# Row block 0 of the weights in three pieces, dummies that read a constant, and logits copied apart

## The chip, the cores and the metric

The kernel runs on one core of one Trainium2 chip. The metric is the device time of one execution in microseconds (us).

## The reference

Two layers with residuals over a sequence x of 1024 tokens (32 x 32) with 512 features:

```python
# layer 0: dense, plus a mixture of 8 experts of rank 16, top 2, chosen per token
base   = x @ W0.T
logits = x @ Wr.T + 5.0 * one_hot(language_id)
gates  = softmax over the top 2 of logits, 0 elsewhere
x      = x + base + 2.0 * einsum((x @ A_e) * gates_e, B_e)
# layer 1: dense, plus a low-rank term (rank 32) chosen by the labeler of the token
x      = x + x @ W1.T + 0.5 * (x @ A1[labeler]) @ B1.T
```

All tensors are float32.

## The kernel before

**The plan.** The two layers are multiplied out first. "Left" is I + W0, "right" is I + W1 with the labelers' A1 beside it (672 columns), and their product mn = left x right serves both layers at once. Every factor of a product is split into a high half (rounded to fp32r) and a low half (the rest), and each product is high x high, high x low and low x high. ScalarE makes the high halves (`hi`, line 238), VectorE the low ones (`lo`, line 323), and TensorE multiplies (`mm`, line 484).

**The row blocks.** The contraction of 512 rows is cut into 4 row blocks of 128 (k = 0 to 3). A row block of the weights, `lr_raw[:, k]`, has 1184 columns: 512 of left (blocks j = 0 to 3 of 128) and 672 of right (part a: columns 0 to 383, part b: 384 to 671, in different PSUM banks). The identity is added on the fly by VectorE to one block of left and one of right (`add_eye`, line 329). SyncE issues all transfers on one queue. Row block 0 comes in two pieces: `first_in` (part b of right and left blocks 2 and 3, 272 KB) and `rest_in` (left blocks 0 and 1 and part a, 320 KB). Row block 1 is issued behind them, row block 2 after `rest_in`, row block 3 after row block 1, and then B0, x and the rest.

**The start of TensorE.** It waits for VectorE's memset of `zeros` (line 331), runs seven dummy matmuls of 512 columns and one of 128 on it, and then the 24 products of row block 0 (lines 560 to 585) in an order written out by hand, with a wait ahead of each group. Each row block after it has 24 more, and row block 3 finishes mn bank by bank.

**The middle.** TensorE multiplies b0 by right (`cd`), then `narrow(t)` for 8 tiles of 128 tokens: x by the 296 narrow columns (160 labeler, 128 expert, 8 logit columns). ScalarE copies each result of 296 columns from PSUM to `hb` (`h_out`, line 284). After four tiles VectorE finds the top two, gates the expert columns (`top_two`, `gate`, lines 389 to 422), TensorE transposes them (`transpose_hg`, line 516), ScalarE and VectorE split them (`hgT_half`). The second half of the tokens follows, and between them VectorE picks the labeler's columns (`pick_labeler`), whose result `low_x3` TensorE transposes (line 529).

**The end.** `wide(n)` multiplies x by mn for 9 output blocks, `experts_out` and `labelers_out` add to them, ScalarE and VectorE copy them out alternately, and SyncE stores them.

Of the kernel before, what the change touches and what calls it, by code (L numbers as in the profile page):

```python
# [12 lines left out]
P = 128  # L13
# [5 lines left out]
def build(nc, x, ids, lr, b0, aw, b1, out):  # L19
# [33 lines left out]
    with ExitStack() as ctx:  # L53
        def sb(name, shape, dt=F32):
            return ctx.enter_context(nc.sbuf_tensor(name, shape, dt))

        def sem(name):
            return ctx.enter_context(nc.semaphore(name))
# [26 lines left out]
        warm = sb("warm", [P, 1])  # L85
        zeros = sb("zeros", [P, P // 2])

# [23 lines left out]

        NEAR = 2 * P
        FAR = D - NEAR
        part_a, part_b = slice(0, CUT), slice(CUT, RW)
        narrow_cols = slice(D, D + NW)
        low_x_cols, hg_cols, logit_cols = slice(0, LR), slice(LR, LR + ER), slice(LR + ER, NW)

        def r_raw(k, s=slice(0, RW)):
            base = NEAR if k == 0 else D
            return lr_raw[:, k, base + s.start:base + s.stop]  # L120
# [3 lines left out]

        l0_near, l0_far = lr_raw[:, 0, 0:NEAR], lr_raw[:, 0, NEAR + RW:D + RW]


        def far(k):
            return range(2, 4) if k < 2 else range(0, 2)
# [15 lines left out]

        first_in, rest_in = sem("first_in"), sem("rest_in")
        lr_in = [sem(f"lr_in{k}") for k in range(K)]
        b0_in, aw_in, ids_in, b1_in = sem("b0_in"), sem("aw_in"), sem("ids_in"), sem("b1_in")
        x_in = [[sem(f"x_in{c}{k}") for k in range(K)] for c in range(CH)]

        iota_set, ident_set, zeros_set = sem("iota_set"), sem("ident_set"), sem("zeros_set")
        hot_set, masks_ready, top_exp_set, warmed = sem("hot_set"), sem("masks_ready"), sem("top_exp_set"), sem("warmed")

        l0_far_hi_ok, l0_near_hi_ok, l0_lo_ok = sem("l0_far_hi_ok"), sem("l0_near_hi_ok"), sem("l0_lo_ok")
        r0_a_hi_ok, r0_b_hi_ok = sem("r0_a_hi_ok"), sem("r0_b_hi_ok")
# [6 lines left out]
        b1_hi_ok, b1_lo_ok = sem("b1_hi_ok"), sem("b1_lo_ok")  # L162
        eye_ok = sem("eye_ok")
# [4 lines left out]
        h_done, hb_ok = sem("h_done"), sem("hb_ok")  # L168
        logits_ok, top_val_ok, top_idx_ok, gap_ok = sem("logits_ok"), sem("top_val_ok"), sem("top_idx_ok"), sem("gap_ok")
# [16 lines left out]
        def blk(j):  # L186
            return slice(j * P, (j + 1) * P)
# [12 lines left out]
        @block.sync  # L200
        def _(sp):
            sp.dma_start(lr_raw[:, 0, NEAR + CUT:], lr[:, 0, NEAR + CUT:]).then_inc(first_in, 16)
            sp.dma_start(lr_raw[:, 0, 0:NEAR + CUT], lr[:, 0, 0:NEAR + CUT]).then_inc(rest_in, 16)

            sp.dma_start(lr_raw[:, 1, :], lr[:, 1, :]).then_inc(lr_in[1], 16)
            sp.wait_ge(rest_in, 16)
            sp.dma_start(lr_raw[:, 2, :], lr[:, 2, :]).then_inc(lr_in[2], 16)
            sp.wait_ge(lr_in[1], 16)
            sp.dma_start(lr_raw[:, 3, :], lr[:, 3, :]).then_inc(lr_in[3], 16)
            sp.dma_start(b0_raw[:, :, :], b0).then_inc(b0_in, 16)  # L210
            sp.wait_ge(lr_in[2], 16)
# [24 lines left out]
        def _(act):  # L236
            def hi(out_, in_, ok):
                act.activation(out_, in_, ACT.Copy).then_inc(ok, 1)  # L238
# [3 lines left out]

            act.wait_ge(first_in, 16)
            for i, j in enumerate(far(0)):
                hi(l_hi[:, 0, blk(j)], l0_far[:, blk(i)], l0_far_hi_ok)
            act.wait_ge(rest_in, 16)
            hi(l_hi[:, 0, blk(1)], l0_near[:, blk(1)], l0_near_hi_ok)
            act.wait_ge(eye_ok, 1)
            hi(l_hi[:, 0, blk(0)], l0_near[:, blk(0)], l0_near_hi_ok)
            hi(r_hi[:, 0, part_a], r_raw(0, part_a), r0_a_hi_ok)  # L250
            for k in range(1, K):
                act.wait_ge(lr_in[k], 16)
                hi(l_hi[:, k, pair(far(k))], l_raw(k, pair(far(k))), l_far_hi_ok)
                act.wait_ge(eye_ok, k + 1)
                hi(r_hi[:, k, 0:RW], r_raw(k), r_hi_ok)
                hi(l_hi[:, k, pair(near(k))], l_raw(k, pair(near(k))), l_near_hi_ok)
# [25 lines left out]
            def h_out(t):  # L282
                act.wait_ge(h_done, t + 1)
                act.activation(hb[:, t, :], h_bank(t)[:, 0:NW], ACT.Copy).then_inc(hb_ok, 1)  # L284

# [35 lines left out]
        def _(dve):  # L321
# [3 lines left out]
            def add_eye(k):  # L325
                dve.wait_ge(lr_in[k] if k > 0 else rest_in, 16)
                blocks = lr_raw[:, k, 0:(D + RW) // P * P].rearrange("p (b c) -> p b c", c=P)
                both = blocks[:, 0:3:2, :] if k == 0 else blocks[:, k:k + K + 1:K, :]
                dve.tensor_tensor(both, both, ident[:, :].unsqueeze(1).to_broadcast([P, 2, P]), ALU.add).then_inc(eye_ok, 1)

            dve.memset(zeros[:, :], 0.0).then_inc(zeros_set, 1)  # L331
            dve.wait_ge(first_in, 16)
            dve.tensor_copy(r_hi[:, 0, part_b], r_raw(0, part_b)).then_inc(r0_b_hi_ok, 1)  # L333
            dve.wait_ge(r0_b_hi_ok, 1)
            lo(r_lo[:, 0, part_b], r_raw(0, part_b), r_hi[:, 0, part_b], r0_b_lo_ok)
            dve.wait_ge(ident_set, 2)
            add_eye(0)
            dve.wait_ge(l0_far_hi_ok, 2)
            lo(l_lo[:, 0, pair(far(0))], l0_far, l_hi[:, 0, pair(far(0))], l0_lo_ok)
            dve.wait_ge(l0_near_hi_ok, 2)  # L340
            lo(l_lo[:, 0, pair(near(0))], l0_near, l_hi[:, 0, pair(near(0))], l0_lo_ok)
            dve.wait_ge(r0_a_hi_ok, 1)
# [58 lines left out]
            def gate(c):  # L401
# [80 lines left out]
        def _(pe):  # L482
# [84 lines left out]
            for n, j in enumerate((1, 0)):
                pe.wait_ge(l0_near_hi_ok, n + 1)
                high_high(part_b, b_bank(j), j, 0, start=True)
                high_low(part_b, b_bank(j), j, 0)  # L570
            pe.wait_ge(l0_lo_ok, 1)
            for j in far(0):
                low_high(part_b, b_bank(j), j, 0)
# [3 lines left out]
            for j in far(0):
                low_high(part_a, a_bank(j), j, 0)
            pe.wait_ge(l0_lo_ok, 2)
            for j in near(0):  # L580
                low_high(part_b, b_bank(j), j, 0)
                low_high(part_a, a_bank(j), j, 0)
# [135 lines left out]
```

## Time and profile before

| what | us |
|---|---|
| median of 3 runs | 74.2 (73.95 to 74.34) |
| profiled execution | 74.63 |
| its span, first to last instruction | 72.6 |
| TensorE busy | 69.1 |
| VectorE busy | 41.3 |
| ScalarE busy | 26.0 |
| GpSimd busy | 0.8 |

Rows of the timeline read: start in us, duration in us, engine, line, operation, output <- input, shapes, count; in brackets the idle time before it and what ended that. PE is TensorE's matmul, PEld its weight load, DVE VectorE, ACT ScalarE, POOL GpSimd, SPq SyncE's queue. A row with a count over one merges neighbours.

### The profile page before, as it was taken

The numbers are of one execution on the slowest core, as the hardware profiler recorded it, in microseconds if no ns is written. First come the engines' busy times: TensorE is split into PE (matmuls) and PEld (weight loads), VectorE is DVE, ScalarE is ACT, GpSimd is POOL, SyncE is SP. The second block draws the span as 40 slices with busy tenths as digits, with TensorE's granted clock in tenths as the row PEclk, the third lists the DMA queues.
The fourth block names the chain that finished last, engine by engine and source line by source line (L and its number), as shares of the span: only waits on it lengthen the run. The fifth ranks groups of instructions, "written<-read, shape, count | busy, mean of one in ns | idle before, by whom it ended". The sixth has DMA issues, their size and how long they took to land.

```text
span 72.6 us, 1053 instructions
## 1 busy us (share of the span) xinstructions
PE 69.1 (95%) x400; PEld 62.2 (86%) x400; DVE 41.3 (57%) x109; ACT 26.0 (36%) x56; POOL 0.8 (1%) x8
## 2 busy tenths in 40 slices
PE   4999999999999999999999999999999999999960
PEld 1379999999999999999998988888888887889940
DVE  0096865999999800099209899946159960303200
ACT  5277545996896223232252100005050000305020
POOL 4000000000000000000000000000000000000000
PEclk9999999999999999999999999999999999999999
DMA  0898799998100000000000000000009600000942
GB/s 2 281 395 266 248 271 352 376 376 308 34 0 0 0 0 0 0 5 9 0 0 0 0 0 0 0 0 0 0 0 335 243 9 0 0 0 0 351 155 72
DMA packets 3716, 7.42 MB, mean 102 GB/s; under 512 B 544, under 2 KB 800, under 8 KB 3712
## 3 DMA queue, kind: packets, MB, share of 16 engines
q1 hardware_dynamic: 3712, 7.37, 29.3%
q8 instruction: 3, 0.05, 0.3%
q14 instruction: 1, 0.01, 0.0%
HBM read 5.27 MB, written 2.10 MB: 101 GB/s over the span
## 4 chain that ended last, share of the span: by engine, by line
PE 95%; ACT 1%; issue 0%; DVE 0%
PE ps L484 93%; PE ps L516 1%; PE ps L529 1%; ACT xy L301 1%; DVE zeros L331 0%
## 5 line engine op out<-in xcount | busy, mean ns | idle before, releaser
L484 PE MATMUL ps<-x_hi,mn_hi 128*128 128x512 f32 (+1 forms) x36 | 13.5, 375 | 0.0
L484 PE MATMUL ps<-x_hi,mn_lo 128*128 128x512 f32 (+1 forms) x36 | 13.2, 367 | 0.0
L484 PE MATMUL ps<-x_lo,mn_hi 128*128 128x512 f32 (+1 forms) x36 | 13.2, 366 | 0.0
L484 PE MATMUL ps<-mn_lo,x_hi 128*128 128x296 f32 x32 | 9.5, 298 | 0.0
L484 PE MATMUL ps<-mn_hi,x_lo 128*128 128x296 f32 x32 | 9.5, 298 | 0.0
L484 PE MATMUL ps<-mn_hi,x_hi 128*128 128x296 f32 x32 | 9.5, 298 | 0.0
L484 PE MATMUL ps<-r_hi,l_hi 128*128 128x288 f32 (+1 forms) x32 | 7.9, 338 | 0.0
L484 PEld LDWEIGHTS ps<-x_hi,mn_lo 128*128 128x128 f32 x36 | 6.8, 188 | 1.2
L484 PE MATMUL ps<-r_lo,l_hi 128*128 128x288 f32 (+1 forms) x32 | 7.7, 334 | 0.0
L484 PEld LDWEIGHTS ps<-x_lo,mn_hi 128*128 128x128 f32 x36 | 6.8, 189 | 1.0
L484 PEld LDWEIGHTS ps<-x_hi,mn_hi 128*128 128x128 f32 x36 | 6.8, 188 | 1.0
L238 ACT ACTIVATE lowT<-ps 96x512 fp32r<-96x512 f32 x2 | 1.2, 594 | 16.8 <-PE ps L529 16.8
L484 PE MATMUL ps<-r_hi,l_lo 128*128 128x288 f32 (+1 forms) x32 | 7.0, 321 | 0.0
L484 PE MATMUL ps<-hgT_hi,cd 128*128 128x512 f32 (+1 forms) x18 | 6.5, 368 | 0.0
L284 ACT ACTIVATE hb<-ps 128x296 f32<-128x296 f32 x8 | 3.3, 418 | 8.6 <-PE ps L484 8.5
L484 PEld LDWEIGHTS ps<-r_hi,l_hi 128*128 128x128 f32 x32 | 5.9, 205 | 0.4 <-DVE r_hi L333 0.4
L484 PEld LDWEIGHTS ps<-mn_hi,x_hi 128*128 128x128 f32 x32 | 6.0, 189 | 0.0
L484 PEld LDWEIGHTS ps<-mn_hi,x_lo 128*128 128x128 f32 x32 | 6.0, 189 | 0.0
L484 PEld LDWEIGHTS ps<-mn_lo,x_hi 128*128 128x128 f32 x32 | 6.0, 189 | 0.0
L460 DVE COPY xy<-ps 128x512 f32<-128x512 f32 (+1 forms) x4 | 2.4, 622 | 6.3 <-PE ps L484 6.3
L484 PEld LDWEIGHTS ps<-r_lo,l_hi 128*128 128x128 f32 x32 | 5.9, 205 | 0.0
L301 ACT ACTIVATE xy<-ps 128x512 f32<-128x512 f32 (+1 forms) x5 | 2.6, 553 | 9.3 <-PE ps L484 9.3
(77 smaller groups left out, 108.2 us busy)
## 6 DMA issues: line engine op xcount, KB each, us to landing
xy<-in_x SPq DMA_DIRECT2D x8, 256.0 KB, 5.4
out<-xy SPq DMA_DIRECT2D x7, 256.0 KB, 2.4
lr_raw<-in_lr SPq DMA_DIRECT2D x3, 592.0 KB, 4.2
lr_raw<-in_lr SPq DMA_DIRECT2D x1, 320.0 KB, 3.3
lr_raw<-in_lr SPq DMA_DIRECT2D x1, 272.0 KB, 2.9
aw_raw<-in_aw SPq DMA_DIRECT2D x1, 272.0 KB, 5.6
b_raw<-in_b SPq DMA_DIRECT2D x1, 256.0 KB, 5.9
out<-xy SPq DMA_DIRECT2D x2, 128.0 KB, 1.7
```

Of the source, the lines that this page charges most:

```text
L238: act.activation(out_, in_, ACT.Copy).then_inc(ok, 1)
L284: act.activation(hb[:, t, :], h_bank(t)[:, 0:NW], ACT.Copy).then_inc(hb_ok, 1)
L301: act.activation(xy[:, o, s], acc(n), ACT.Copy).then_inc(out_ok[n], 1)
L460: dve.tensor_copy(xy[:, o, s], acc(n)).then_inc(out_ok[n], 1)
L484: return nc.tensor.matmul(to, stationary, moving, start=start, stop=stop)
L516: last = nc.tensor.transpose(bank[4 + c][:, blk(i)], hb[:, t, hg_cols], ident[:, :])
L529: last = nc.tensor.transpose(bank[4][0:3 * R1, blk(i)], low_x3[:, t, :, :].rearrange("p h r -> p (h r)"), ident[:, :])
```

## The change

Three edits. Row block 0 is laid out and fetched in three pieces: part b of right with left block 2, left blocks 3, 1 and 0, and part a. Each left block gets semaphores of its own, the additions of the identity to left and right are two instructions, and TensorE's products of row block 0 are reordered. The dummies read the framework's constant bfloat16 1.0, and `zeros`, its memset and the wait go. `h_out` copies the 8 logit columns first and the other 288 after, `top_two` waits for the first copy alone, and the gating for both.

```diff
-            sp.dma_start(lr_raw[:, 0, NEAR + CUT:], lr[:, 0, NEAR + CUT:]).then_inc(first_in, 16)
-            sp.dma_start(lr_raw[:, 0, 0:NEAR + CUT], lr[:, 0, 0:NEAR + CUT]).then_inc(rest_in, 16)
+            sp.dma_start(lr_raw[:, 0, piece_b], lr[:, 0, piece_b]).then_inc(b_in, 16)
+            sp.dma_start(lr_raw[:, 0, piece_l], lr[:, 0, piece_l]).then_inc(l_in, 16)
+            sp.dma_start(lr_raw[:, 0, piece_a], lr[:, 0, piece_a]).then_inc(a_in, 16)
 
             sp.dma_start(lr_raw[:, 1, :], lr[:, 1, :]).then_inc(lr_in[1], 16)
-            sp.wait_ge(rest_in, 16)
+            sp.wait_ge(a_in, 16)
...
-            act.wait_ge(first_in, 16)
-            for i, j in enumerate(far(0)):
-                hi(l_hi[:, 0, blk(j)], l0_far[:, blk(i)], l0_far_hi_ok)
-            act.wait_ge(rest_in, 16)
-            hi(l_hi[:, 0, blk(1)], l0_near[:, blk(1)], l0_near_hi_ok)
-            act.wait_ge(eye_ok, 1)
-            hi(l_hi[:, 0, blk(0)], l0_near[:, blk(0)], l0_near_hi_ok)
+            act.wait_ge(b_in, 16)
+            hi(l_hi[:, 0, blk(2)], l0_raw(2), l0_hi_ok[2])
+            act.wait_ge(l_in, 16)
+            hi(l_hi[:, 0, blk(3)], l0_raw(3), l0_hi_ok[3])
+            hi(l_hi[:, 0, blk(1)], l0_raw(1), l0_hi_ok[1])
+            act.wait_ge(l0_eye_ok, 1)
+            hi(l_hi[:, 0, blk(0)], l0_raw(0), l0_hi_ok[0])
+            act.wait_ge(r0_eye_ok, 1)
             hi(r_hi[:, 0, part_a], r_raw(0, part_a), r0_a_hi_ok)
...
                 act.wait_ge(h_done, t + 1)
-                act.activation(hb[:, t, :], h_bank(t)[:, 0:NW], ACT.Copy).then_inc(hb_ok, 1)
+                act.activation(hb[:, t, logit_cols], h_bank(t)[:, logit_cols], ACT.Copy).then_inc(logit_cols_ok, 1)
+                act.activation(hb[:, t, 0:logit_cols.start], h_bank(t)[:, 0:logit_cols.start], ACT.Copy).then_inc(hb_ok, 1)
...
-            dve.memset(zeros[:, :], 0.0).then_inc(zeros_set, 1)
-            dve.wait_ge(first_in, 16)
+            dve.wait_ge(b_in, 16)
             dve.tensor_copy(r_hi[:, 0, part_b], r_raw(0, part_b)).then_inc(r0_b_hi_ok, 1)
+            l0_lo(2)
             dve.wait_ge(r0_b_hi_ok, 1)
             lo(r_lo[:, 0, part_b], r_raw(0, part_b), r_hi[:, 0, part_b], r0_b_lo_ok)
             dve.wait_ge(ident_set, 2)
-            add_eye(0)
-            dve.wait_ge(l0_far_hi_ok, 2)
-            lo(l_lo[:, 0, pair(far(0))], l0_far, l_hi[:, 0, pair(far(0))], l0_lo_ok)
-            dve.wait_ge(l0_near_hi_ok, 2)
-            lo(l_lo[:, 0, pair(near(0))], l0_near, l_hi[:, 0, pair(near(0))], l0_lo_ok)
+            dve.wait_ge(l_in, 16)
+            add_eye_0(l0_raw(0), l0_eye_ok)
+            dve.wait_ge(a_in, 16)
+            add_eye_0(r_raw(0, slice(0, P)), r0_eye_ok)
+            for j in (3, 1, 0):
+                l0_lo(j)
...
-                dve.wait_ge(hb_ok, (c + 1) * TPC)
+                dve.wait_ge(logit_cols_ok, (c + 1) * TPC)
...
+                dve.wait_ge(hb_ok, (c + 1) * TPC)
                 dve.tensor_tensor(hb[:, s, hg_cols].rearrange("p j (e r) -> p j e r", e=E),
...
-            pe.wait_ge(zeros_set, 1)
-            z = zeros[:, :].bitcast(mybir.dt.bfloat16)
+            ones = nc.const_aps.tensor(1.0, [P, P], mybir.dt.bfloat16)
             for _ in range(WARMUPS):
-                mm(bank[7].rearrange("p (j t) -> p j t", j=TPC), z, z.unsqueeze(1).to_broadcast([P, TPC, P]), start=True, stop=True)
-
+                mm(bank[7].rearrange("p (j t) -> p j t", j=TPC), ones, ones.unsqueeze(1).to_broadcast([P, TPC, P]), start=True, stop=True)
...
             pe.wait_ge(r0_b_hi_ok, 1)
+            pe.wait_ge(l0_hi_ok[2], 1)
+            high_high(part_b, b_bank(2), 2, 0, start=True)
+            pe.wait_ge(l0_lo_ok[2], 1)
+            low_high(part_b, b_bank(2), 2, 0)
+            for j in (3, 1):
+                pe.wait_ge(l0_hi_ok[j], 1)
                 high_high(part_b, b_bank(j), j, 0, start=True)
             pe.wait_ge(r0_b_lo_ok, 1)
-            for j in far(0):
+            for j in (2, 3, 1):
                 high_low(part_b, b_bank(j), j, 0)
+            pe.wait_ge(l0_hi_ok[0], 1)
+            high_high(part_b, b_bank(0), 0, 0, start=True)
+            high_low(part_b, b_bank(0), 0, 0)
             pe.wait_ge(r0_a_hi_ok, 1)
-            for j in range(K):
+            for j in (2, 3, 1, 0):
                 high_high(part_a, a_bank(j), j, 0, start=True)
```

`l0_lo(j)` waits for the high half of left block j and makes its low half; `add_eye_0` adds the identity to one block of 128 columns.

## Rows read from the trace of the kernel before

**Rows 1.** The page: TensorE's busy time, and the last chain by engine.

```profile
PE 69.1 (95%) x400; PEld 62.2 (86%) x400; DVE 41.3 (57%) x109; ACT 26.0 (36%) x56; POOL 0.8 (1%) x8
...
PE 95%; ACT 1%; issue 0%; DVE 0%
```

**Rows 2.** The last chain in order of time: start, duration, what.

```profile
0.99 35.89 PE ps L484 x224
...
70.14 0.38 ACT xy L301
```

**Rows 3.** Timeline of all engines, 0 to 14 us.

```profile
0.31 0.10 POOL L711 MEMSET const-bfloat16-1.0<- 128x1 bf16 x1
...
0.74 0.38 SPq L202 DMA_DIRECT2D lr_raw<-in_lr  x1
0.82 0.11 DVE L331 MEMSET zeros<- 128x64 f32 x1 [0.82 <-PEq L711]
...
0.99 3.27 PE L484 MATMUL ps<-zeros 128*128 128x512 bf16 x8 [0.99 <-DVE zeros L331]
...
1.18 0.42 SPq L203 DMA_DIRECT2D lr_raw<-in_lr  x1
...
3.65 0.51 ACT L238 ACTIVATE l_hi<-lr_raw 128x128 fp32r<-128x128 f32 x2 [1.43 <-DMA lr_raw<-in_lr]
3.65 0.31 DVE L333 CAST r_hi<-lr_raw 128x288 fp32r<-128x288 f32 x1 [2.72 <-DMA lr_raw<-in_lr]
4.00 0.46 DVE L323 TENSOR_TENSOR r_lo<-lr_raw,r_hi 128x288 fp32r<-128x288 f32 x1
4.08 0.50 PEld L484 LDWEIGHTS ps<-r_hi,l_hi 128*128 128x128 f32 x2 [0.40 <-DVE r_hi L333]
...
4.46 0.31 ACT L238 ACTIVATE l_hi<-lr_raw 128x128 fp32r<-128x128 f32 x1 [0.30 <-DMA lr_raw<-in_lr]
...
5.87 0.42 ACT L238 ACTIVATE l_hi<-lr_raw 128x256 fp32r<-128x256 f32 x1 [0.16 <-DMA lr_raw<-in_lr]
...
6.68 0.77 ACT L238 ACTIVATE r_hi<-lr_raw 128x672 fp32r<-128x672 f32 x1 [0.39 <-DVE lr_raw L329]
...
8.93 1.39 PE L484 MATMUL ps<-r_hi,l_hi 128*128 128x384 f32 x8
```

**Rows 4.** Timeline of TensorE's matmuls, 5.6 to 6.6 us.

```profile
6.16 0.42 PE L484 MATMUL ps<-r_hi,l_lo 128*128 128x288 f32 x1
...
6.40 0.31 PE L484 MATMUL ps<-r_hi,l_lo 128*128 128x288 f32 x1
6.55 0.51 PE L484 MATMUL ps<-r_hi,l_hi 128*128 128x384 f32 x2
```

**Rows 5.** The page, transfers: size, and us from issue to landing.

```profile
lr_raw<-in_lr SPq DMA_DIRECT2D x1, 272.0 KB, 2.9
```

**Rows 6.** Windows: busy by engine, granted clock, DMA share, GB/s.

```profile
3.00:3.25 0.25, 0.25 (x2) 0.15 (x1) 0.00 (x0) 0.00 (x0) 0.00 (x0) 1.00 1.03 402
```

**Rows 7.** Tile lr_raw, VectorE's low halves: ns minimum, median, maximum.

```profile
L323 DVE TENSOR_TENSOR l_lo<-lr_raw,l_hi x5: 417/685/686, 4.9 to 13.6; 128x512 fp32r<-128x512 f32 x3, 128x256 fp32r<-128x256 f32 x2
```

**Rows 8.** Timelines around the last logits copy and the low-rank transpose.

```profile
33.53 0.69 DVE L420 TENSOR_TENSOR hb<-hb,gates 128x512 f32<-128x512 f32 x1
...
36.71 0.60 PE L516 MATMUL ps<-ident,hb 128*128 128x128 f32 x4
36.91 0.42 ACT L284 ACTIVATE hb<-ps 128x296 f32<-128x296 f32 x1 [1.22 <-PE ps L484]
...
37.35 0.60 ACT L238 ACTIVATE hgT_hi<-ps 128x512 fp32r<-128x512 f32 x1
...
47.68 0.36 DVE L450 COPY low_x<-low 128x384 f32<-128x384 f32 x1
...
48.22 0.57 PEld L529 LDWEIGHTS ps<-ident,low_x 128*96 128x96 f32 x4
```

**Rows 9.** Line 241, ScalarE's one-column exponential: ns.

```profile
L241 ACT ACTIVATE warm<-top_exp x1: 202/202/202, 2.0 to 2.0; 128x1 f32<-128x1 f32 x1
```

More of the change, by code:

```diff
@@ L85, in build @@
         warm = sb("warm", [P, 1])
-        zeros = sb("zeros", [P, P // 2])
         hb = sb("hb", [P, TILES, NW])
@@ L110, in build @@
         bank = [ps[:, n, :] for n in range(8)]
-        NEAR = 2 * P
-        FAR = D - NEAR
         part_a, part_b = slice(0, CUT), slice(CUT, RW)
@@ L116, in build @@
         low_x_cols, hg_cols, logit_cols = slice(0, LR), slice(LR, LR + ER), slice(LR + ER, NW)
+        piece_b, piece_l, piece_a = slice(CUT, RW + P), slice(RW + P, RW + D), slice(0, CUT)
+        l0_place = {2: 0, 3: 1, 1: 2, 0: 3}
         def r_raw(k, s=slice(0, RW)):
-            base = NEAR if k == 0 else D
+            base = 0 if k == 0 else D
             return lr_raw[:, k, base + s.start:base + s.stop]
@@ L123, in l_raw, with l0_raw @@
             return lr_raw[:, k, s]
-        l0_near, l0_far = lr_raw[:, 0, 0:NEAR], lr_raw[:, 0, NEAR + RW:D + RW]
+        def l0_raw(j):
+            return lr_raw[:, 0, RW + l0_place[j] * P:RW + (l0_place[j] + 1) * P]
         def far(k):
@@ L144, in h_bank @@
             return bank[(7, 5, 6)[t % 3]]
-        first_in, rest_in = sem("first_in"), sem("rest_in")
+        b_in, l_in, a_in = sem("b_in"), sem("l_in"), sem("a_in")
         lr_in = [sem(f"lr_in{k}") for k in range(K)]
@@ L149, in build @@
         x_in = [[sem(f"x_in{c}{k}") for k in range(K)] for c in range(CH)]
-        iota_set, ident_set, zeros_set = sem("iota_set"), sem("ident_set"), sem("zeros_set")
+        iota_set, ident_set = sem("iota_set"), sem("ident_set")
         hot_set, masks_ready, top_exp_set, warmed = sem("hot_set"), sem("masks_ready"), sem("top_exp_set"), sem("warmed")
-        l0_far_hi_ok, l0_near_hi_ok, l0_lo_ok = sem("l0_far_hi_ok"), sem("l0_near_hi_ok"), sem("l0_lo_ok")
+        l0_hi_ok, l0_lo_ok = [sem(f"l0_hi_ok{j}") for j in range(K)], [sem(f"l0_lo_ok{j}") for j in range(K)]
         r0_a_hi_ok, r0_b_hi_ok = sem("r0_a_hi_ok"), sem("r0_b_hi_ok")
@@ L162, in build @@
         b1_hi_ok, b1_lo_ok = sem("b1_hi_ok"), sem("b1_lo_ok")
-        eye_ok = sem("eye_ok")
+        l0_eye_ok, r0_eye_ok, eye_ok = sem("l0_eye_ok"), sem("r0_eye_ok"), sem("eye_ok")
         a_done, b_done = sem("a_done"), sem("b_done")
@@ L166, in build @@
         cd_hi_ok, cd_lo_ok = sem("cd_hi_ok"), sem("cd_lo_ok")
-        h_done, hb_ok = sem("h_done"), sem("hb_ok")
+        h_done, logit_cols_ok, hb_ok = sem("h_done"), sem("logit_cols_ok"), sem("hb_ok")
         logits_ok, top_val_ok, top_idx_ok, gap_ok = sem("logits_ok"), sem("top_val_ok"), sem("top_idx_ok"), sem("gap_ok")
@@ L253, in _ @@
                 hi(l_hi[:, k, pair(far(k))], l_raw(k, pair(far(k))), l_far_hi_ok)
-                act.wait_ge(eye_ok, k + 1)
+                act.wait_ge(eye_ok, k)
                 hi(r_hi[:, k, 0:RW], r_raw(k), r_hi_ok)
@@ L325, in add_eye, with add_eye_0, l0_lo @@
             def add_eye(k):
-                dve.wait_ge(lr_in[k] if k > 0 else rest_in, 16)
+                dve.wait_ge(lr_in[k], 16)
                 blocks = lr_raw[:, k, 0:(D + RW) // P * P].rearrange("p (b c) -> p b c", c=P)
-                both = blocks[:, 0:3:2, :] if k == 0 else blocks[:, k:k + K + 1:K, :]
+                both = blocks[:, k:k + K + 1:K, :]
                 dve.tensor_tensor(both, both, ident[:, :].unsqueeze(1).to_broadcast([P, 2, P]), ALU.add).then_inc(eye_ok, 1)
-            dve.memset(zeros[:, :], 0.0).then_inc(zeros_set, 1)
-            dve.wait_ge(first_in, 16)
+            def add_eye_0(block, ok):
+                dve.tensor_tensor(block, block, ident[:, :], ALU.add).then_inc(ok, 1)
+            def l0_lo(j):
+                dve.wait_ge(l0_hi_ok[j], 1)
+                lo(l_lo[:, 0, blk(j)], l0_raw(j), l_hi[:, 0, blk(j)], l0_lo_ok[j])
+            dve.wait_ge(b_in, 16)
             dve.tensor_copy(r_hi[:, 0, part_b], r_raw(0, part_b)).then_inc(r0_b_hi_ok, 1)
+            l0_lo(2)
             dve.wait_ge(r0_b_hi_ok, 1)
@@ L549, in labelers_out @@
                 mm(acc(n), b1_stack[:, blk(o)], lowT[:, c, cols], stop=True).then_inc(wide_done, 1)
-            pe.wait_ge(zeros_set, 1)
-            z = zeros[:, :].bitcast(mybir.dt.bfloat16)
+            ones = nc.const_aps.tensor(1.0, [P, P], mybir.dt.bfloat16)
             for _ in range(WARMUPS):
-                mm(bank[7].rearrange("p (j t) -> p j t", j=TPC), z, z.unsqueeze(1).to_broadcast([P, TPC, P]), start=True, stop=True)
+                mm(bank[7].rearrange("p (j t) -> p j t", j=TPC), ones, ones.unsqueeze(1).to_broadcast([P, TPC, P]), start=True, stop=True)
             for _ in range(SHORT_WARMUPS):
-                mm(bank[7][:, 0:P], z, z, start=True, stop=True)
+                mm(bank[7][:, 0:P], ones, ones, start=True, stop=True)
             pe.wait_ge(r0_b_hi_ok, 1)
-            for n, j in enumerate(far(0)):
-                pe.wait_ge(l0_far_hi_ok, n + 1)
+            pe.wait_ge(l0_hi_ok[2], 1)
[4 more added lines that the diff above has]
+                pe.wait_ge(l0_hi_ok[j], 1)
                 high_high(part_b, b_bank(j), j, 0, start=True)
             pe.wait_ge(r0_b_lo_ok, 1)
-            for j in far(0):
+            for j in (2, 3, 1):
                 high_low(part_b, b_bank(j), j, 0)
[L567 to L573, printed above, removed]
+            pe.wait_ge(l0_hi_ok[0], 1)
+            high_high(part_b, b_bank(0), 0, 0, start=True)
+            high_low(part_b, b_bank(0), 0, 0)
             pe.wait_ge(r0_a_hi_ok, 1)
-            for j in range(K):
+            for j in (2, 3, 1, 0):
                 high_high(part_a, a_bank(j), j, 0, start=True)
[L577 to L580, printed above, removed]
+            low_high(part_a, a_bank(2), 2, 0)
+            for j in (3, 1, 0):
+                pe.wait_ge(l0_lo_ok[j], 1)
                 low_high(part_b, b_bank(j), j, 0)
@@ L699 @@
     lr = np.concatenate([left, right], 2)
-    lr[:, 0] = np.concatenate([left[:, 0, :2 * P], right[:, 0], left[:, 0, 2 * P:]], 1)
+    blocks = [left[:, 0, j * P:(j + 1) * P] for j in (2, 3, 1, 0)]
+    lr[:, 0] = np.concatenate([right[:, 0], *blocks], 1)
     b1 = np.asarray(inputs["L1_cond_lora_B_w"]).T
```

## The prediction

> **What bounds the kernel now.** I read the page first: TensorE is busy for 95% of the span, and the chain of waits that ends last runs through it for 95% as well [rows 1]. The chain in order of time says the same in another way: TensorE's matmuls start at 0.99 us and run with nothing between them until ScalarE's last copy at 70.14 us [rows 2]. Such a kernel gets shorter in two ways only: its first real product starts earlier, or a column of it costs less. So I went to the first 7 us of the timeline.
>
> There, four things are to be seen. The eight dummy matmuls start at 0.99, after VectorE's memset of the zeros at 0.82 [rows 3]. The first piece of the weights lands at 3.65: both ScalarE and VectorE wait for it until then. VectorE's cast takes 0.31, to 3.96, and TensorE's first real weight load follows at 4.08, 0.12 later. That 0.12 I use for every hand-over to TensorE. The dummies are seven of 512 columns and one of 128. The third thing is their rate: products of 288 columns start 0.24 apart (6.16, 6.40), which is 1.2 GHz, and the one at 6.40 has the next 0.15 behind it (6.55), so the clock rose to 2.4 GHz at about 6.42 [rows 4]. The granted clock reads 1.00 in a window before that as well [rows 6], so the level has to be read from the starts. Before the rise the engine had worked without a pause since 0.99. At 1.2 GHz the dummies need (7 x 512 + 128) / 1.2 = 3.09 us and stop taking columns at 4.08: just when the real products are ready. The fourth: between 4.1 and 6.4 each microsecond does only half of what it would do later, so **a microsecond won there is worth 0.5 us at the end**, unless the rise moves too.
>
> **The change part by part.**
>
> *Dummies from a constant.* The constant bfloat16 1.0 is written by GpSimd at 0.31 in any case, ahead of the barrier after which the queues begin their own work (SyncE's first transfer at 0.74) [rows 3]. TensorE then waits for no memset. Its first matmul falls between 0.74 (with SyncE) and 0.99 (no gain). I take 0.80, close to VectorE's own first instruction at 0.82, since TensorE passes the same barrier: 0.19 earlier. They then end at 0.80 + 3.09 = 3.89. Columns and count stay. The constant is read with step zero, which no row shows; I take no cost for it, and dummies 5% slower (0.15) would give back what the earlier landing wins. VectorE loses a memset of 0.11 that nothing else was behind.
>
> *Three pieces instead of two.* The first was 272 KB, now it is (672 + 128 - 384) x 4 B x 128 = 208 KB, so 64 KB less are ahead of the first product. While it came, the queue moved 402 GB/s [rows 6]: 65.5 thousand bytes / 402 GB/s = 0.16 us, so it lands at 3.49. Bounds: 0 if the landing of 2.9 us [rows 5] is all fixed, 0.68 if it were all in proportion to bytes (2.9 x 64 / 272). The measured rate is the nearest row. The second piece before, 320 KB, landed 0.81 after the first (4.46 against 3.65), which is 404 GB/s, so the bytes set it and not a fixed cost. The two pieces of 192 KB then follow at 0.49 each: 3.98 and 4.47. The whole row block lands when it did. SyncE issues one transfer more, one such step being 0.44 (0.74 to 1.18) [rows 3]; row block 1 is thus issued about 0.45 later, at 2.1. It landed at 5.87, 1.41 after the second piece, and the first piece spent 2.9 - 272 x 1.024 / 402 = 2.2 on other things than its bytes; 2.1 + 2.2 + 1.41 = 5.7, so it lands at 5.87 still, or 0.45 later if every issue counts. Row block 2 waits for the last piece and is issued at 4.47 as before. Behind row block 1 the high half of right began at 6.68 and took 0.77, and its products began at 8.93 [rows 3]: over 1.4 are spare.
>
> The Trainium skill (DMA: Bandwidth & Descriptors, Bandwidth) speaks against cutting transfers up: "Batch DMAs to ≥1 MiB for ≥75% of peak". This case's trace does not follow it for transfers queued one behind another: 320 KB behind 272 KB moved at 404 GB/s. What it would do here is the rival of the late pieces below.
>
> *The order of the first products.* With 3.49 as the start: the cast ends at 3.80, TensorE's weight load is at 3.92, when the dummies have ended (3.89). So the real products begin 0.16 earlier. ScalarE's high half of a block takes 0.31 alone (at 4.46), two take 0.51, so one starts 0.20 to 0.22 behind the other and 0.09 lie under it. Block 2's ends at 3.80. VectorE's low half of one block is new: 256 columns took 0.42 and 512 took 0.69 [rows 7], so 128 take 0.28; it starts at 3.86 and ends at 4.14. TensorE does high by high of block 2 (0.24, to 4.16 from 3.92) and then waits for that low half until 4.14 + 0.12 = 4.26. That is the added wait: 0.10 with TensorE idle, all later products queued behind it. These then wait no further: block 3 lands at 3.98, its high half is there at 4.29 + 0.12 = 4.41, and the engine comes at 4.50; block 1's at 4.51 + 0.12 = 4.63 against 4.74; VectorE's low half of part b, now behind the low half of block 2, at 4.64 + 0.12 = 4.76 against 4.98. The two additions, 0.28 each, end near 4.95 and 5.2; block 0 is there at 5.45 against 5.70, part a, whose 384 columns take some 0.53 on ScalarE (between 256 in 0.42 and 672 in 0.77), at 5.25 + 0.53 + 0.12 = 5.90 against 6.18. VectorE's columns are the same in more instructions, so it reaches the addition for row block 1 at about 6.5 instead of 6.2, inside the 1.4 spare. So of 0.16 remain 0.16 - 0.10 = **0.06 us at 1.2 GHz**.
>
> *The clock.* If it rises at 6.42 as before, 0.06 us at half speed is a gain of 0.03 us. If it rises 0.19 earlier, with the dummies, it gives another 0.19 / 2 = 0.10. No row tells which; I take the middle of 0.03 and 0.13, **0.08 us**.
>
> *Logits copied apart.* Each of eight copies from PSUM (0.42) becomes one of 8 columns and one of 288. The nearest row for the small one is ScalarE's one-column exponential, 0.20 alone [rows 9]; behind one another, 0.09 of it may lie under the next, so 0.11 to 0.20 each. Ahead of the last copy ScalarE waited 1.22 us for TensorE [rows 8] and the tiles are alike, so the copies have that much room. VectorE's routing of the first half starts some 0.2 earlier, but its last step ended at 33.53 + 0.69 = 34.22 and TensorE transposes at 36.71: nobody waited. The place that counts is the last copy [rows 8]: it starts at 36.91, and the high half of the transposed gates behind it at 37.35, released by the transposes. It now starts at 36.91 + 0.11 + 0.41 - 0.09 = 37.34 at best and 37.52 at worst. From it hangs VectorE's longest unbroken chain, down to the copy that ends at 47.68 + 0.36 = 48.04; TensorE loads it at 48.22, and 0.06 is spare after the hand-over of 0.12. Cost: 0 to 0.17 - 0.06 = 0.11. I take 0: the pitch of ScalarE's pair at 3.65 is the nearest row, and the load itself lies under a matmul for 0.22 more (0.57 for four loads). The new wait of the gating for the rest of the copy is over long before it is asked for (the routing of the first half reaches that step at 33.53, some 2.7 after its own start).
>
> **Sum.** 0.08 + 0 of gain. The profiled execution took 74.63 us with a span of 72.6 and 2.0 around it; it would take 74.55, with a span of 72.5. It lies 0.43 above the median of the runs, 74.2; carried over, the forecast is **74.1 us**.
>
> **The rivals.**
>
> *The clock rises much earlier (17%).* Dummies that start earlier, or what they hold, could shift the rise by more than 0.19. For it: the rise is the only thing that a kernel without a gap has to give. Against it: no row shows it move, and the three times before lie within 0.39. Row blocks 1 and on have their data in time for up to 1.4 us of it. At 5.0 in place of 6.42 it gives 1.42 / 2 = 0.71: 74.1 - 0.6 = 73.5; it is measurable from 0.6 us on. The ceiling is 1.2 (rise before the first product, 2.5 / 2). The Trainium skill (TensorE: Matmul & The Clock Gate, part 1) says that the same kernel changes its clock after a different number of slow matmuls from run to run; the trace has one execution and can't show it, and the spread of 0.39 speaks for little of it.
>
> *The clock rises later (11%), the slower side.* Before the rise TensorE had no pause; now it gets short ones, at about 3.9 and of 0.10 at 4.16, where block 2's low half is awaited. If they put the rise off, each microsecond costs 0.5. From 0.2 later the gain is gone, from 0.95 later the kernel is measurably slower; 1.2 later gives 74.1 + 0.6 = 74.7. Against it: 0.1 in 5.6 us is little.
>
> *The pieces come late, or the copies cost (13%).* Taking 0.81 from piece to piece whatever its size, as between the two before, block 3 lands at 4.30 and TensorE waits 0.23 more. Of 0.06 gained become 0.17 lost, 0.09 at the end: 74.3. The last copy's 0.11 ends at 74.2 as well. If the first piece lands no earlier, the change doesn't do what it says, and it ends at 74.3.
>
> **How the numbers follow.** The forecast, 74.1, has 59%. About 0.5% (0.37 us) is what a measurement here tells from no change. Both the forecast and the third rival (13%) are within it. Of the early rise nearly all is faster, of the late rise nearly all slower; I leave a little for the spread of 0.39 in the times: faster 0.18, same 0.70, slower 0.12. For the range I take the forecast's bounds, 74.0 to 74.3, and go out to the halves of the two clock cases that lie nearest: 73.6 to 74.5.
>
> **What would show it.** Right: dummies at 0.80, the first piece at 3.49, the first real load at 3.92, a pause of about 0.1 for block 2's low half, the rise at 6.2 to 6.4, TensorE at the load of the three-fold low rank with no pause. Wrong: a landing of the second piece after 4.1, a rise outside 6.0 to 6.8, or a pause near 48.

## The result, and the profile after

The changed kernel takes 74.99 us (median of 6 runs, 74.63 to 75.26) against 74.19 of the kernel before (6 runs, 73.95 to 74.76): ratio 1.0102, interval 1.0072 to 1.0132. It is **slower by 1.0%**, where 74.1 was forecast and 73.6 to 74.5 was the range. All ratios here and below leave out executions more than 1.5% above the fastest of their kernel, which are seven of 13 in e7, seven of 12 in e9, four of 12 in e12, three of 12 in e8 and at most three of any other.

The two profiled executions both took 74.63, with spans of 72.6 and 72.8. Of the changed kernel it is the shortest of six (the other spans are 73.0 to 73.5), of the kernel before it is one 0.44 above the median. So a trace shows where the time of its own execution goes, and the runs show how much the change costs.

The timeline of the changed kernel, 0 to 14 us, with the rows that answer to [rows 3]:

```profile
0.77 3.25 PE L498 MATMUL ps<-const-bfloat16-1.0 128*128 128x512 bf16 x8 [0.77 <-PEq L723]
...
3.15 0.31 DVE L344 CAST r_hi<-lr_raw 128x288 fp32r<-128x288 f32 x1 [3.15 <-DMA lr_raw<-in_lr]
...
3.65 0.51 ACT L241 ACTIVATE l_hi<-lr_raw 128x128 fp32r<-128x128 f32 x2 [0.18 <-DMA lr_raw<-in_lr]
...
3.79 0.59 PE L498 MATMUL ps<-r_hi,l_hi 128*128 128x288 f32 x1
...
4.17 0.44 PE L498 MATMUL ps<-r_hi,l_lo 128*128 128x288 f32 x1
...
5.20 0.29 DVE L337 TENSOR_TENSOR lr_raw<-lr_raw,ident 128x128 f32<-128x128 f32 x1 [0.85 <-DMA lr_raw<-in_lr]
...
6.10 0.65 PEld L498 LDWEIGHTS ps<-r_hi,l_hi 128*128 128x128 f32 x4 [0.16 <-ACT r_hi L241]
...
6.86 0.42 DVE L334 TENSOR_TENSOR lr_raw<-lr_raw,ident 128x256 f32<-128x256 f32 x1 [0.22 <-DMA lr_raw<-in_lr]
...
12.74 0.42 ACT L241 ACTIVATE l_hi<-lr_raw 128x256 fp32r<-128x256 f32 x1 [1.64 <-DMA lr_raw<-in_lr]
```

The start does what the change was made for: dummies from 0.77, first piece at 3.15 (3.65 before), second at 3.65, first product at 3.79 (4.11 before). Then it turns. The third piece completes row block 0 at 5.20, where it was complete at 4.46; TensorE's weight load waits 0.16 for part a; row block 1 lands at 6.86 instead of 5.87, and row block 3 at 12.74, where the timeline of the kernel before has

```profile
11.60 0.42 ACT L238 ACTIVATE l_hi<-lr_raw 128x256 fp32r<-128x256 f32 x1 [1.62 <-DMA lr_raw<-in_lr]
```

The chain that ended last, in order of time (start, us, what), no longer runs on TensorE alone as in [rows 2]. It comes from SyncE's issues through the transfers and VectorE, and meets TensorE at 20 us:

```profile
1.65 0.42 SPq L206
...
2.11 4.73 DMA lr_raw<-in_lr
...
6.86 5.86 DMA lr_raw<-in_lr
...
12.74 0.44 DVE lr_raw L334
...
16.06 2.41 DVE x_lo L328 x4
18.46 1.48 DVE mn_lo L328 x3
...
20.08 16.97 PE ps L498 x120
```

The wait itself, in TensorE's timeline: its last product of mn started at 19.62 and is 0.13 long by its neighbours, so it stood for 0.33 us until VectorE's second low half of mn was there.

```profile
20.08 0.41 PE L498 MATMUL ps<-r_hi,b_hi 128*128 128x384 f32 x1 [0.17 <-DVE mn_lo L328]
```

VectorE's low halves of mn began at 19.02 here and at 17.88 in the kernel before: 1.14 later, the same 1.14 by which row block 3 landed later (12.74 - 11.60). The first row is of the changed kernel, the second of the kernel before:

```profile
19.02 3.40 DVE L328 TENSOR_TENSOR mn_lo<-ps,mn_hi 128x384 fp32r<-128x384 f32 x8
```

```profile
17.88 2.58 DVE L323 TENSOR_TENSOR mn_lo<-ps,mn_hi 128x384 fp32r<-128x384 f32 x6
```

This is the account of two traces. The experiments below show that such a landing of row block 3, and such a wait near 20 us, are also found in kernels that lose nothing.

Why is the third piece late? Windows of both kernels; the last two columns are the busy share of the transfer engines and GB/s. Before:

```profile
3.25:3.50 0.25, 0.25 (x2) 0.00 (x0) 0.00 (x0) 0.00 (x0) 0.00 (x0) 1.00 1.10 430
3.50:3.75 0.25, 0.25 (x2) 0.15 (x1) 0.10 (x1) 0.10 (x1) 0.00 (x0) 1.00 0.97 358
3.75:4.00 0.25, 0.25 (x2) 0.00 (x0) 0.22 (x2) 0.25 (x2) 0.00 (x0) 1.00 1.12 448
4.00:4.25 0.25, 0.25 (x3) 0.17 (x2) 0.25 (x1) 0.16 (x1) 0.00 (x0) 1.00 1.17 484
```

After:

```profile
3.25:3.50 0.25, 0.25 (x2) 0.15 (x1) 0.22 (x2) 0.21 (x1) 0.00 (x0) 1.00 0.62 148
3.50:3.75 0.25, 0.25 (x2) 0.04 (x1) 0.25 (x2) 0.10 (x1) 0.00 (x0) 1.00 1.06 270
3.75:4.00 0.25, 0.25 (x3) 0.25 (x2) 0.25 (x2) 0.25 (x2) 0.00 (x0) 1.00 1.23 299
4.00:4.25 0.25, 0.25 (x3) 0.25 (x3) 0.25 (x2) 0.15 (x1) 0.00 (x0) 1.00 0.72 94
```

From 3.25 to 4.25 the engines moved 203 GB/s (mean of the four) instead of 430, although the third piece had been issued at 1.65 and row block 1 at 2.11. Some 230 KB were not moved in that microsecond, somewhat more than the third piece has. The busy share fell far less, from 1.09 to 0.91 in the mean: the transfer engines did not mostly stand idle, their packets took longer for the bytes that they moved.

### The profile page after: what moved, and what is told of

Read it like the earlier page. It is cut to its first block, busy times and chain, and to the rows that moved or that the text cites. A ratio compares the mean times of both kernels' runs of the same rounds, so it can differ in the third digit from the quotient of the medians.

```text
span 72.8 us, 1066 instructions
## 1 busy us (share of the span) xinstructions
PE 69.3 (95%) x400; PEld 62.2 (85%) x400; DVE 41.3 (57%) x111; ACT 26.2 (36%) x64; POOL 0.8 (1%) x8
## 4 chain that ended last, share of the span: by engine, by line
PE 69%; DMA 15%; DVE 8%; SPq 2%; ACT 2%; issue 1%
PE ps L498 67%; DMA lr_raw<-in_lr 15%; DVE x_lo L328 3%; DVE mn_lo L328 2%; PE ps L530 1%; PE ps L543 1%; ACT r_hi L241 1%; DVE l_lo L328 1%; DVE b_lo L328 1%; DVE lr_raw L334 1%; SPq L206 1%; SPq L205 1%; ACT xy L306 1%; SPq L204 1%; DVE r_lo L328 0%
## 5 line engine op out<-in xcount | busy, mean ns | idle before, releaser
L498 PEld LDWEIGHTS ps<-r_hi,l_lo 128*128 128x128 f32 x32 | 5.5, 192 | 0.0
```

Of the source, the lines that this page charges most:

```text
L498: return nc.tensor.matmul(to, stationary, moving, start=start, stop=stop)
```

## The experiments

Theories. **A**: three short transfers in a row leave the transfer engines short of work, row block 0 is complete late, and from there all row blocks are. **Clock**: the dummies or the constant let the clock rise later. **Copies**: the split logits copies. **Order**: the new order of products and its waits.

In the quoted expectations of e1 to e4 theory 1 is A, theory 2 the clock and theory 3 the copies; later B is the order and C that small pieces cost whoever issues them. In e6 and e12, A1 says that the harm goes by the chain of issues, and A2 that the bytes come late whatever is queued; in e10 the two names stand for what its own expectation says. Every ratio is against the kernel before. First each part of the change by itself.

**e1**, the constant alone:

```diff
-            pe.wait_ge(zeros_set, 1)
-            z = zeros[:, :].bitcast(mybir.dt.bfloat16)
+            z = nc.const_aps.tensor(1.0, [P, P], mybir.dt.bfloat16)
```

> The kernel before, with the dummies on the constant alone. Theory 1, late transfers (the changed kernel loses because row blocks 1 to 3 land about 1.1 us later and VectorE, behind them, makes TensorE wait at the products of B0): transfers are as before, so no wait at 20 us, and the dummies starting at 0.77 let the clock rise somewhat earlier: 73.9 to 74.2. Theory 2, the clock or the constant (the dummies are what costs, with the clock rising later in most executions): 74.8 or more.

Ratio 1.000, 0.9974 to 1.0026. The dummies start at 0.77 and end earlier, and the data that the first product needs comes about when it came: 3.58. The constant costs nothing, and so "clock" falls as the cause of the loss; nor is there a gain from the dummies alone.

**e2**, the logits alone:

```diff
-                act.activation(hb[:, t, :], h_bank(t)[:, 0:NW], ACT.Copy).then_inc(hb_ok, 1)
+                act.activation(hb[:, t, logit_cols], h_bank(t)[:, logit_cols], ACT.Copy).then_inc(logit_cols_ok, 1)
+                act.activation(hb[:, t, 0:logit_cols.start], h_bank(t)[:, 0:logit_cols.start], ACT.Copy).then_inc(hb_ok, 1)
```

> The kernel before, with the logits copied apart alone. Theory 1, late transfers: 74.2, within 0.1. Theory 3, the split copies (VectorE's chain behind the last copy starts later and TensorE waits for the low rank near 48 us): 74.3 to 74.6.

Ratio 0.9968, 0.9939 to 0.9997: no loss, and at best a trace of a gain, which no wait in its trace explains. "Copies" falls.

**e3**, the three pieces and the new order without the other two (zeros memset and waited for, one copy of 296 columns):

> The changed kernel with zeros for the dummies and one logits copy, so only the three pieces and the new order of products stand against the kernel before. Theory 1, late transfers: the whole loss or a little more, 75.0 to 75.2, with row block 3 landing about 1 us after 11.60 and TensorE waiting for VectorE near 20 us. Theory 2, the clock or the constant: 74.1 to 74.3.

Ratio 1.0130, 1.0092 to 1.0168: the whole loss. Row block 0 complete at 5.40, row block 3 at 12.90. The expected wait near 20 us missed: in this trace TensorE stands there for 0.07 only (20.10 to 20.30 for a product of 0.13).

**e4**, one more transfer ahead of row block 1, nearly without bytes:

```diff
+            sp.dma_start(ids_sb[:, :, :], ids).then_inc(ids_in, 16)
             sp.dma_start(lr_raw[:, 1, :], lr[:, 1, :]).then_inc(lr_in[1], 16)
```

> The kernel before, with the 8 KB transfer of the ids moved ahead of row block 1: one more issue (0.45 us of SyncE) and almost no bytes, and the pieces of row block 0 as before. Theory 1a, the late landings come from the additional issue and the slot in the queue: row block 1 lands at 6.3 or later instead of 5.87, row block 3 about 0.5 to 1 us later, and the time rises to 74.4 to 75.0. Theory 1b, they come from the smaller pieces themselves (rows of 1.5 KB, one more piece with its own landing): row block 1 at 5.9, the time 74.2.

Ratio 1.0034, 1.0002 to 1.0067: one more transfer costs about a third of the loss by this estimate, and by its interval anything from nothing to two thirds. Row block 0 stays complete at 4.37. Row block 1 lands at 7.08, but this tells nothing: it does so in e1 as well (7.03), where its issue isn't moved. The rate falls here too, only later: from 3.75 to 4.75 the engines moved 233 GB/s, against 357 (e1), 400 (e2) and 432 (before), though the third transfer has 8 KB. So 1a, the issue and its slot in the queue, is not ruled out as a part of the harm.

Then the pieces.

**e5**, part b with left block 2 first, everything else in one transfer of 384 KB:

```diff
-            sp.dma_start(lr_raw[:, 0, piece_l], lr[:, 0, piece_l]).then_inc(l_in, 16)
-            sp.dma_start(lr_raw[:, 0, piece_a], lr[:, 0, piece_a]).then_inc(a_in, 16)
+            sp.dma_start(lr_raw[:, 0, piece_la], lr[:, 0, piece_la]).then_inc(l_in, 16)
```

> The changed kernel with row block 0 laid out as part b and left block 2 (208 KB), then everything else (384 KB) in one transfer, so two transfers in place of three; order of products, constant and logits as changed. Theory A, the queue runs dry (pieces of 192 KB are moved as fast as SyncE issues the next, so the transfer engines stand still between them and all later row blocks are late): the last of row block 0 lands at 4.3 to 4.5 instead of 5.20, row block 3 before 12.6, and the time is 73.9 to 74.3. Theory B, the order of products or the small first rows are at fault: it stays at 74.9 or more.

Ratio 1.0017, 0.9978 to 1.0056: with the changed order, constant and copies, but two transfers, most or all of the loss is gone. Row block 0 is complete at 4.60, a little later than expected. The part on row block 3 missed: it landed at 12.90 in this execution, and TensorE stood 0.65 near 20 us, twice as long as in the changed kernel.

**e8**, the first two pieces in one transfer of 400 KB and part a behind it:

```diff
-            sp.dma_start(lr_raw[:, 0, piece_b], lr[:, 0, piece_b]).then_inc(b_in, 16)
-            sp.dma_start(lr_raw[:, 0, piece_l], lr[:, 0, piece_l]).then_inc(l_in, 16)
+            sp.dma_start(lr_raw[:, 0, CUT:], lr[:, 0, CUT:]).then_inc(b_in, 16)
```

> The changed kernel with its first two pieces in one transfer of 400 KB and part a, 192 KB, behind it. Theory A (pieces shorter than an issue step let the queue run dry): the big one covers the issues behind it, part a lands at 4.4 to 4.5, row block 3 below 12.6; the first products start at 4.1 to 4.3, so the time is 74.2 to 74.5. Theory C, a small last piece is late by itself: part a lands after 5 and the time is 75.0 or more.

Ratio 0.9995, 0.9964 to 1.0027. Complete at 4.73, later than expected but before 5; a short last piece is not late by itself if the one ahead of it is long. The first product came at 4.70, not at the 4.1 to 4.3 expected.

**e7**, part a issued on ScalarE's queue:

```diff
+            act.dma_start(lr_raw[:, 0, piece_a], lr[:, 0, piece_a]).then_inc(a_in, 16)
             act.wait_ge(top_exp_set, 1)
```

> The changed kernel with part a fetched from ScalarE's queue at the start, beside SyncE's. Theory A (SyncE's issue rate is what leaves the engines idle): three pieces stay, no gap in what the transfer engines move between 3.2 and 4.7, the last of row block 0 by 4.6, and the time 73.8 to 74.4. Theory C, three small pieces cost whoever issues them: 74.8 or more. Part a shares the engines with the first piece, so that one may land 0.1 to 0.4 later.

Ratio 0.9995, 0.9961 to 1.0028, but it rests on six executions, so it says less than the others. In its trace the first piece, which now shares the engines, lands at 4.30, part a at 4.46 and the left blocks last, so row block 0 is complete at 4.78, later than the 4.6 expected. The rate from 3.25 to 4.25 is 419 GB/s: the same three pieces on two queues leave no hole.

**e9**, the one that decides about the order: the kernel before, with its order and its waits, and the second piece cut in two. The waits for that piece (not shown) ask for both of its transfers.

```diff
-            sp.dma_start(lr_raw[:, 0, 0:NEAR + CUT], lr[:, 0, 0:NEAR + CUT]).then_inc(rest_in, 16)
+            sp.dma_start(lr_raw[:, 0, 0:NEAR], lr[:, 0, 0:NEAR]).then_inc(rest_in, 16)
+            sp.dma_start(lr_raw[:, 0, NEAR:NEAR + CUT], lr[:, 0, NEAR:NEAR + CUT]).then_inc(rest_in, 16)
```

> The kernel before with one edit: its second piece of 320 KB comes as two transfers, 128 KB and 192 KB, on one semaphore, so three transfers bring row block 0, and the work, its order and its waits stay. Theory A (a third short transfer on the queue is the whole harm): row block 0 is complete near 5 instead of 4.4, row block 2 after 9, and the time is 74.9 to 75.2. Theory B (the new order of the products and their waits are the harm): 74.2 to 74.4.

Ratio 1.0121, 1.0077 to 1.0164, from five executions. One transfer cut in two makes the loss; "order" falls. So does a late rise of the clock: in this trace two products of 288 columns start at 4.58 and 4.71, 0.13 apart, so TensorE was already at 2.4 GHz there, and the kernel loses all the same. Its timeline, where the second piece is waited for until 5.24 and TensorE stands for it:

```profile
5.24 0.31 ACT L239 ACTIVATE l_hi<-lr_raw 128x128 fp32r<-128x128 f32 x1 [1.23 <-DMA lr_raw<-in_lr]
```

```profile
5.60 0.40 PE L485 MATMUL ps<-r_hi,l_hi 128*128 128x288 f32 x1 [0.60 <-ACT l_hi L239]
```

and its windows have the same hole:

```profile
3.50:3.75 0.25, 0.25 (x2) 0.15 (x1) 0.25 (x1) 0.25 (x2) 0.00 (x0) 1.00 1.03 253
3.75:4.00 0.25, 0.25 (x2) 0.05 (x1) 0.21 (x2) 0.25 (x2) 0.00 (x0) 1.00 0.93 149
4.00:4.25 0.25, 0.25 (x3) 0.25 (x2) 0.25 (x1) 0.01 (x1) 0.00 (x0) 1.00 0.23 62
```

Last, by which way the harm goes on.

**e6**, row block 2 issued after the second piece; **e10**, row block 1 held back until then; **e12**, no wait of SyncE ahead of row blocks 2 and 3; **e11**, the same in the kernel before, with the constant and the split copies.

```diff
# e6
-            sp.wait_ge(a_in, 16)
+            sp.wait_ge(l_in, 16)
# e10
+            sp.wait_ge(l_in, 16)
             sp.dma_start(lr_raw[:, 1, :], lr[:, 1, :]).then_inc(lr_in[1], 16)
# e12 (e11: the same two waits, rest_in in place of a_in)
-            sp.wait_ge(a_in, 16)
...
-            sp.wait_ge(lr_in[1], 16)
```

> The changed kernel with SyncE waiting for the second piece instead of the third ahead of row block 2, so that it is issued at 3.65 and not at 5.20. Theory A1, the harm goes by the chain of issues (third piece late, so row block 2 issued late, so row block 3 late): row block 3 lands below 12.4 and the time is 74.0 to 74.5. Theory A2, the engines lose the time whatever is queued (the bytes are late, not the issues): 74.8 to 75.2.

> The changed kernel with row block 1 issued only when the second piece has landed (3.65), so that nothing stands behind the third piece. Theory A1 (the queue had run dry before the third piece, whatever follows): the third piece lands no earlier than 4.8. Theory A2 (the third piece is late because row block 1 shares the engines with it): it lands at 4.2 to 4.5. Row block 1 lands later in both, and the time is no better than 74.9.

> The kernel before with the constant, the logits copied apart, and without SyncE's waits ahead of row blocks 2 and 3, so that the queue always holds the next transfer; two pieces. If in most executions the landing of row block 3 sets the end (as where TensorE waits near 20 us), the gap in what the transfer engines move near 5.3 goes, row block 3 lands near 9 to 10, the wait near 20 us is gone, and the time is 73.2 to 73.8. If TensorE's own work sets it in most executions, 74.1 to 74.3. If transfers in flight together share the engines, row block 1 is late and the time goes up to 75.

> The changed kernel, three pieces, without SyncE's waits ahead of row blocks 2 and 3. Theory A1 (the harm goes by the late landing of the third piece, which holds back row block 2, and then 3): most of the loss goes, 73.2 to 74.2. Theory A2 (the engines lose the time whatever is queued behind): the waits for part a and row block 1 stay and the time is 74.6 or more.

e6: 1.0080 (1.0052 to 1.0108). Row block 3 lands at 11.57 and the wait near 20 is gone, but the time is hardly better: A1 alone fails. The edit has a price of its own, as row block 1, with row block 2 beside it, lands at 7.66 and TensorE's next product, at 8.94, comes 0.16 late.

e10: 1.0088 (1.0045 to 1.0131). With nothing queued behind it the third piece lands at 4.83, against 5.20 to 5.40 in the others and 4.35 to 4.46 where the kernel before's two transfers are kept: by these traces some 0.4 to 0.5 of the delay is its own, and about as much (0.4 to 0.6) comes from row block 1 beside it. A1 and A2 share it. The time itself tells little, as row block 1, issued at 3.73, lands at 7.65 and TensorE stands for it at 8.9 for 0.6 us.

e12: 1.0052 (1.0019 to 1.0084). Row block 3 is there by 10.40 and about half the loss goes. In its trace row block 0 is complete at 5.39, and TensorE's weight load at 6.29 has stood 0.35 for part a. That the other half is such early waits is argued, not shown. The 73.2 to 74.2 of A1 missed; the 74.6 or more of A2 held, though TensorE has no wait for row block 1 in this trace.

e11: 0.9981 (0.9946 to 1.0015). Row block 3 is there by 10.88, not at the 9 to 10 expected, and nothing is won that can be measured: row block 1, with more queued beside it, lands at 7.42 and TensorE's next product, at 8.70, comes 0.37 late. No kernel that was run beats the kernel before by more than 0.3%.

All of them, landings read as the first work on the data (us), and the start of the narrow products. In e11 and e12 that work on row block 3 came somewhat after its landing.

| kernel | transfers for row block 0 | ratio | row block 0 complete | row block 1 | row block 3 | narrow products |
|---|---|---|---|---|---|---|
| before | 2 | 1 | 4.46 | 5.87 | 11.60 | 23.65 |
| e1 | 2 | 1.0000 | 4.36 | 7.03 | 11.07 | 23.15 |
| e2 | 2 | 0.9968 | 4.39 | 6.70 | 12.82 | 23.90 |
| e4 | 2 | 1.0034 | 4.37 | 7.08 | 10.96 | 23.70 |
| e5 | 2 | 1.0017 | 4.60 | 7.10 | 12.90 | 24.00 |
| e8 | 2 | 0.9995 | 4.73 | 6.16 | 12.14 | 23.58 |
| e11 | 2 | 0.9981 | 4.35 | 7.42 | 10.88 | 23.54 |
| e7 | 3, two queues | 0.9995 | 4.78 | 6.27 | 12.80 | 23.90 |
| after | 3 | 1.0102 | 5.20 | 6.86 | 12.74 | 23.83 |
| e3 | 3 | 1.0130 | 5.40 | 7.12 | 12.90 | 24.07 |
| e9 | 3 | 1.0121 | 5.24 | 7.24 | 13.22 | 24.33 |
| e6 | 3 | 1.0080 | 5.29 | 7.66 | 11.57 | 23.77 |
| e10 | 3 | 1.0088 | 4.83 | 7.65 | 13.36 | 24.47 |
| e12 | 3 | 1.0052 | 5.39 | 6.93 | 10.40 | 23.83 |

From the start of the narrow products to the last matmul it is 46.17 in every one, so all differences arise ahead of it. The column "row block 0 complete" parts the kernels: up to 4.78 the ratio is at most 1.0034, from 4.83 on it is 1.0052 or more. The landings of row blocks 1 and 3 do not part them: with two transfers they lie between 5.87 and 7.42 and between 10.88 and 12.90, and the changed kernel's 6.86 and 12.74 lie inside.

## Why the prediction was wrong

**The step that failed** is "the whole row block lands when it did". I took the two pieces of 192 KB at the queue's rate, 0.49 us each, from one gap between two long transfers, and had them at 3.98 and 4.47. The second came at 3.65, 0.50 behind the first and as estimated; the third came at 5.20, which is 1.55 us for 192 KB. I had checked that each transfer was issued early enough, and bounded a late issue, but not that transfers of 0.5 us in a row keep the engines at their rate. The rival of the late pieces came nearest, with the wrong piece and the wrong price: 0.81 from the first to the second, 0.09 at the end, 74.3. And the list of signs of being wrong had the landing of the second piece, not of the third. That three transfers on one queue make the loss is shown (e3 and e9 against e1, e5 and e8).

**The second error is in the cover.** For a late row block I named 1.4 us of cover, read where row block 1's products begin. The tightest place lies at 20 us, where TensorE needs VectorE's second low half of mn: six low halves took 2.58, so the second was made at about 17.88 + 0.86 = 18.74, and TensorE came at 19.98: with the hand-over some 1.1 to spare. In the changed kernel's trace a delay of 1.14 and an engine 0.2 earlier used that up and left the wait of 0.33. That place stood in no group of rows of mine. But it does not explain the loss: TensorE stands there longer in e2 (0.71) and e5 (0.65), which lose nothing that can be measured, and hardly in e3 (0.07), which has the whole loss. By which waits a late row block 0 becomes 1.0% stays open.

**The premise was doubtful too.** The prediction counted a microsecond won at the first product as 0.5 at the end. In the traces of e7 and e8 the first product starts at 4.75 and 4.70, 0.6 later than before, and their ratios are 0.9995. In e8's trace the products from 5.17 to 5.85 are 0.13 to 0.15 apart, so the clock rose over a microsecond earlier than in the kernel before, which makes up for it: the narrow products start at 23.58, against 23.65. So the start alone did not set the end.

**The balance of the changed trace.** First product 0.32 earlier; the stretch at 1.2 GHz shorter by some 0.2, worth 0.1 (the product at 5.85 is the first short one, 0.35 against 0.44; before, the one at 6.40); part a waited for, 0.16; the wait at 20 us and the product behind it, 0.33 + 0.08 (0.25 to the next where 0.17 is usual). That is +0.15, and the narrow products start 0.18 later. The other 0.6 of the medians' difference lies between executions, of which there is one trace each; e3 and e9, each with an interval that begins above 1.007, show that it is not chance, but not how it divides between early waits and late landings. e6 and e12, in which row blocks 2 and 3 are issued earlier, keep 0.8 and 0.5%.

**What held.** Dummies at 0.77 (0.80 said). The first landing was won and more, inside the bounds of 0 to 0.68, where 0.16 counted the bytes alone. The two traces say 0.50, but they are the latest and the earliest of their kinds: 272 KB landed first at 3.50 to 3.65 in six traces (mean 3.57), 208 KB at 3.15 to 3.36 in the six with it alone at the front of one queue (mean 3.27), so some 0.3 is the better figure. The first product then came as the dummies ended, 0.77 + 3.09 = 3.86 by my count. The pause for block 2's low half, 0.10 said, doesn't show: the second product starts 0.38 behind the first, as it did before (4.11 to 4.48, 0.37). The copies cost nothing: the one of 8 columns takes 0.18 and the next starts 0.07 behind it,

```profile
37.09 0.18 ACT L288 ACTIVATE hb<-ps 128x8 f32<-128x8 f32 x1 [1.16 <-PE ps L498]
37.16 0.41 ACT L289 ACTIVATE hb<-ps 128x288 f32<-128x288 f32 x1
```

and the loads of the low rank at 48.39 wait for nobody. The rivals of the clock: it rose at about 5.9 and not 6.4, which is just outside the 6.0 to 6.8 allowed, but e1, which has the same dummies, has neither a gain nor a loss, and e9 loses with an early rise, so neither of them is what happened.

The Trainium skill (DMA: Bandwidth & Descriptors, Bandwidth) had the rule that I weighed and set aside, "Batch DMAs to ≥1 MiB for ≥75% of peak". In direction the runs agree with it: 203 GB/s in the hole against 430. They disagree with its size as a limit, since 272 and 320 KB in a row ran at 400 GB/s.

## What to carry to other kernels

Cutting a transfer to get its first part earlier works (some 0.3 us for 64 KB less here), and the price stands behind it: look at when the last part lands and at all that is issued on its landing. From 3.25 to 4.25 us two transfers of 190 to 400 KB in a row kept 344 to 430 GB/s (e4, with 8 KB behind them, 313); three on one queue, each of 130 to 270 KB, moved 167 to 204. And cover is to be read at the tightest place of the whole chain behind a transfer, engine by engine, not at the first use of its data. A chain read from one execution is a candidate, and shows its worth only against kernels that do not lose: here the wait near 20 us was in some of them too.

## What the runs showed of the hardware that was not expected

**Transfers vary between executions more than the kernels differ.** With two transfers on an unchanged queue row block 1 landed at 5.87 (before), 7.03 (e1) and 6.70 (e2), row block 3 at 11.60, 11.07 and 12.82. The trace that the prediction rests on was one with early landings, and so one where only TensorE seemed to bind; in e2's, with the same transfers, TensorE waits at 20 us:

```profile
20.16 0.41 PE L486 MATMUL ps<-r_hi,b_hi 128*128 128x384 f32 x1 [0.54 <-DVE mn_lo L324]
```

**So does the clock's rise.** In the kernel before products of 288 columns were 0.24 apart up to 6.40. In e2, whose dummies are the same and also start at 0.99, they start at 4.57, 4.70, 4.84 and 4.99, 0.13 to 0.15 apart:

```profile
4.57 0.42 PE L486 MATMUL ps<-r_lo,l_hi 128*128 128x288 f32 x2
...
4.84 0.31 PE L486 MATMUL ps<-r_hi,l_hi 128*128 128x288 f32 x1
4.99 0.29 PE L486 MATMUL ps<-r_lo,l_hi 128*128 128x288 f32 x1
```

The engine had done nearly the same before either rise: the same dummies, and a first product at 4.02 against 4.11. In e2's trace an early rise and a late landing of row block 3 offset each other; that this is why the times spread so little is a guess. The Trainium skill (TensorE: Matmul & The Clock Gate, part 1) says that the number of slow matmuls varies from run to run; these traces agree, with over 1.8 us between two of them.

**Open:** what holds the third transfer back. It was issued at 1.65, and from 3.25 to 4.25 the engines moved 203 GB/s with another transfer behind it (after) and 167 without (e10), at busy shares of 0.91 and 0.59. So a lack of work, as theory A has it, is not shown as the reason. Whether it is the number of transfers, their size or the rate at which SyncE issues them was not told apart; that e4 with 8 KB as the third transfer dips as well speaks for the number, and that e7 with two queues does not dip speaks for the queue or its issues. Open too is how the late row block 0 turns into the time lost.
